# Attention stage: the order of work in every engine's round is rewritten

**Profiler page.** One profiled execution on the slowest core, in us unless ns is written; L12 is line 12 of the kernel. 1 busy time (PEld: TensorE's weight loads), 2 busy tenths in 40 slices (PEclk: granted clock), 3 DMA queues, 4 the chain that ended last, 5 costly groups with the idle time before them and its releaser, 6 DMA issues. The chain is left out here.

```text
span 1495.9 us, 33447 instructions
## 1 busy us (share of the span) xinstructions
PE 1184.5 (79%) x9397; PEld 892.3 (60%) x9399; DVE 962.4 (64%) x2795; ACT 598.9 (40%) x1399; POOL 731.7 (49%) x947
## 2 busy tenths in 40 slices
PE   1688888888888888699899967888885268999871
PEld 1466666666666665366566635766665167888640
DVE  3576677767677775766466635788866595677533
ACT  0255555555555555111244412444452104555310
POOL 4465666666566664001255347654321005555376
PEclk9999899999899999899999968999998558999995
DMA  9544455454555442600133311021000002335325
GB/s 200 125 116 108 114 121 121 108 124 109 117 121 116 110 122 56 241 24 11 28 84 79 69 41 29 22 51 29 15 16 15 29 0 55 79 75 74 61 53 154
DMA packets 120801, 120.55 MB, mean 81 GB/s; under 512 B 21088, under 2 KB 108608, under 8 KB 115744
## 3 DMA queue, kind: packets, MB, share of 16 engines
q1 hardware_dynamic: 111200, 99.84, 26.4%
q0 software_dynamic: 9536, 19.90, 7.3%
HBM read 72.63 MB, written 41.03 MB: 76 GB/s over the span
## 5 line engine op out<-in xcount | busy, mean ns | idle before, releaser
L587 DVE TENSOR_REDUCE neg_max<-s 128x2 f32<-128x512 f32 (+1 forms) x384 | 251.9, 682 | 108.4 <-PE s L303 108.0
L450 ACT ACTIVATE probs<-st 128x512 f32<-128x512 f32 x384 | 221.3, 593 | 186.6 <-PE st L324 178.2
L616 POOL TENSOR_SCALAR_AFFINE_SELECT probs<-probs 128x512 f32<-128x512 f32 x256 | 161.1, 638 | 179.5 <-ACT probs L450 179.1
L1074 POOL DMA_INDIRECT e_xs<-table,e_at x170 | 161.3, 949 | 130.8 <-DVE e_h L1186 58.4
L324 PE MATMUL st<-Qs,Ks 73*128 73x256 bf16 (+1 forms) x1024 | 157.6, 259 | 46.8 <-DMA Qs<-shift_rows 45.6
L303 PE MATMUL s<-Ks,Qs 128*128 128x128 bf16 (+1 forms) x1536 | 162.6, 232 | 39.6 <-DMA Qs<-zeros_bf 38.5
L1132 PE MATMUL e_gb<-e_gu,e_xsT 128*128 x522 | 178.5, 453 | 0.5 <-DVE e_h L1186 0.4
L303 PEld LDWEIGHTS s<-Ks,Qs 128*128 128x128 bf16 (+1 forms) x1536 | 123.6, 105 | 65.1 <-DMA Qs<-zeros_bf 26.2
L1169 ACT ACTIVATE e_gate<-e_gb,e_xs 128x128 f32<-128x128 f32 (+1 forms) x261 | 94.5, 398 | 111.5 <-PE e_gb L1132 111.3
L1180 DVE COPY e_hT<-e_hb 128x256 f32<-128x256 f32 x170 | 72.1, 424 | 82.7 <-PE e_hb L1141 82.7
L345 PE MATMUL o<-probs,V 128*32 128x256 f32 (+1 forms) x2048 | 115.6, 346 | 0.9 <-POOL probs L616 0.9
(11 more groups left out here) (212 smaller groups left out, 2368.0 us busy)
## 6 DMA issues: line engine op xcount, KB each, us to landing
Ks<-k_parts SPq DMA_DIRECT2D x96, 192.0 KB
Qs<-q_parts SPq DMA_DIRECT2D x96, 192.0 KB
e_sorted_y<-e_ys SPq DMA_DIRECT2D x41, 256.0 KB, 2.2
k_parts<-parts SPq DMA_DIRECT2D x32, 192.0 KB, 2.1
q_parts<-parts SPq DMA_DIRECT2D x32, 192.0 KB, 2.4
table<-xn SPq DMA_DIRECT2D x32, 132.0 KB, 2.2
table<-xn SPq DMA_DIRECT2D x8, 528.0 KB, 4.0
q_parts<-parts SPq DMA_DIRECT2D x32, 128.0 KB, 2.3
```

The source lines that it names most:

```text
L450: nc.scalar.activation(probs[g][:, part * 512:(part + 1) * 512], st_bank[i % ST_BANKS][:, :], ACT.Exp, scale=scale).then_inc(exp_done, 1)
L587: nc.vector.tensor_reduce(by_tile[:, t, h1:h1 + nh], s_bank[i % S_BANKS][:, 0:nh * (t + 1) * P].rearrange("p (h k) -> p h k", h=nh), AX.X, ...
L616: nc.gpsimd.affine_select(out=tile, in_=tile, compare_op=ALU.is_ge, fill=0.0, base=0, pattern=[[0, GH], [1, P]], channel_multiplier=-1).th ...
L1074: nc.gpsimd.indirect_dma_start(out=xs[u][:, :], out_offset=None, in_=m.table, in_offset=bass.IndirectOffsetOnAxis(ap=at[c][:, u:u + 1], ax ...
```

**Timings so far.**

- device time, median of 3 runs: 1502.41 us (1500.92 to 1504.66)
- profiled execution: own time: 1497.64 us
- profiled execution: span: 1495.9 us
- granted TensorE clock, whole span: 0.909 of full speed
- 200 to 500 us (inside attention): TensorE busy: 250.34 us of 300
- the same stretch: VectorE, ScalarE, GpSimd busy: 215.42, 168.49, 191.68 us
- the same stretch: DMA engines' busy share, traffic, granted clock: 0.50, 118 GB/s, 0.95

**Computes.**

```python
x = x + _L0_attn_ref(_layernorm(x), W_qkv, b_qkv, W_o, b_o)   # x: 32 sequences x 256 x 128
# in _L0_attn_ref, 16 heads of 8:
scores = einsum('bhqd,bhkd->bhqk', Q, K) / sqrt(8)
attn = softmax(scores + causal, axis=-1)
O = einsum('bhqk,bhkd->bhqd', attn, V)
return O.reshape(b, t, d) @ W_o.T + b_o
```

**Modification.** The pieces of each engine's round become functions of their own, with the same instructions in them, and each round calls them in a new order. SyncE sends half 0's row before xT. In SIDE, "v" and "shift1" change places. GpSimd's cut is called by half and its splits stand between the cuts; the norms of the two tiles are called one at a time; the sum's reciprocal for the routing score is no longer right behind the sum. The maxima's row still goes by two transfers through DRAM.

```diff
-    SIDE = [("v", B), ("shift1", C), ("x2T", R), ("oT", E), ("logits", R), ("onT", E), ("x1T", A),
-            ("shift0", B), ("qk", A), ("proj", E)]
+    SIDE = [("shift1", C), ("v", B), ("x2T", R), ("oT", E), ("logits", R),
+            ("onT", E), ("x1T", A), ("shift0", B), ("qk", A), ("proj", E)]
...
+            if on(j, c, B):
+                send_shift(j, c, B, 0)
             if on(j, c, R):
                 side_data(sp, j, c, "x2T")
                 sp.dma_start(xT[:, bass.ds(b * T, T)], xn2T[:, :]).then_inc(xT_out, 16)
-            if on(j, c, B):
-                send_shift(j, c, B, 0)
```

More of the change, by code:

```diff
@@ L287, in scores @@
         def scores(j, c, i):
+            if not on(j, c, B):
+                return
             b, p, n = seq(j, c, B)
@@ L308, in shifted_scores @@
         def shifted_scores(j, c, i):
+            if not on(j, c, C):
+                return
             b, p, n = seq(j, c, C)
@@ L328, in weigh @@
         def weigh(j, c, lag, g):
+            if not on(j, c, lag):
+                return
             b, p, n = seq(j, c, lag)
@@ L348, in weigh @@
             last.then_inc(pv_done, 1)
-        def iteration(j, c):
[L351 to L424, removed]
@@ new lines, in project_values @@
+        def project_values(j, c):
+            if not on(j, c, B):
+                return
+            dst, filled = fill(j, c, "v")
+            _, p, _ = seq(j, c, B)
+            side_data(pe, j, c + B - A, "x1T")
+            for t in range(TPB):
+                last = nc.tensor.matmul(dst[:, t * D:(t + 1) * D], xn1T[:, p, t * P:(t + 1) * P],
+                                        w.wv[:, :], start=(t == 0), stop=(t == TPB - 1),
+                                        skip_group_check=True)
+            last.then_inc(filled, 1)
@@ new lines, in transpose_norm2, with transpose_outputs @@
+        def transpose_norm2(j, c):
+            if not on(j, c, R):
+                return
+            b, p, n = seq(j, c, R)
+            dst, filled = fill(j, c, "x2T")
+            pe.wait_ge(ln2_out, 2 * b + 2)
+            for t in range(TPB):
+                last = nc.tensor.transpose(dst[:, t * P:(t + 1) * P], xn2[:, t, 0:D], w.ident[:, :])
+            last.then_inc(filled, 1)
+        def transpose_outputs(j, c):
+            if not on(j, c, E):
+                return
+            b, p, n = seq(j, c, E)
+            pe.wait_ge(o_drained, SETS * b + SETS)
+            dst, filled = fill(j, c, "oT")
+            for t in range(TPB):
+                for g in range(SETS):
+                    last = nc.tensor.transpose(dst[:, (SETS * t + g) * P:(SETS * t + g + 1) * P],
+                                               OT[:, p, g, t * P:(t + 1) * P], w.ident[:, :])
+            last.then_inc(filled, 1)
@@ new lines, in router @@
+        def router(j, c):
+            if not on(j, c, R):
+                return
+            dst, filled = fill(j, c, "logits")
+            side_data(pe, j, c, "x2T")
+            for t in range(TPB):
+                last = nc.tensor.matmul(dst[:, t * E0:(t + 1) * E0], xn2T[:, t * P:(t + 1) * P],
+                                        w.router0[:, :], start=(t == 0), stop=(t == TPB - 1),
+                                        skip_group_check=True)
+            last.then_inc(filled, 1)
@@ new lines, in transpose_weighed, with transpose_norm1 @@
+        def transpose_weighed(j, c):
+            if not on(j, c, E):
+                return
+            dst, filled = fill(j, c, "onT")
+            side_data(pe, j, c, "oT")
+            for t in range(TPB):
+                last = nc.tensor.transpose(dst[:, t * P:(t + 1) * P], On[:, t, :], w.ident[:, :])
+            last.then_inc(filled, 1)
+        def transpose_norm1(j, c):
+            if not on(j, c, A):
+                return
+            b, p, n = seq(j, c, A)
+            dst, filled = fill(j, c, "x1T")
+            pe.wait_ge(ln1_out, 2 * b + 2)
+            for t in range(TPB):
+                last = nc.tensor.transpose(dst[:, t * P:(t + 1) * P], xn1[:, t, :], w.ident[:, :])
+            last.then_inc(filled, 1)
@@ new lines, in project_queries_keys @@
+        def project_queries_keys(j, c):
+            if not on(j, c, A):
+                return
+            b, p, n = seq(j, c, A)
+            dst, filled = fill(j, c, "qk")
+            side_data(pe, j, c, "x1T")
+            nc.tensor.matmul(dst[:, 0:T], w.wq[:, :], xn1T[:, p, :], start=True, stop=False,
+                             skip_group_check=True)
+            nc.tensor.matmul(dst[:, T:2 * T], w.wk[:, :], xn1T[:, p, :], start=False, stop=True,
+                             skip_group_check=True).then_inc(filled, 1)
@@ new lines, in project_outputs @@
+        def project_outputs(j, c):
+            if not on(j, c, E):
+                return
+            dst, filled = fill(j, c, "proj")
+            side_data(pe, j, c, "onT")
+            for t in range(TPB):
+                last = nc.tensor.matmul(dst[:, t * D:(t + 1) * D], OnT[:, t * P:(t + 1) * P], w.wo[:, :],
+                                        start=(t == 0), stop=(t == TPB - 1), skip_group_check=True)
+            last.then_inc(filled, 1)
+        def iteration(j, c):
+            scores(j, c, 0)
+            shifted_scores(j, c, 0)
+            scores(j, c, 1)
+            transpose_shift(j, c, C, 1)
+            shifted_scores(j, c, 1)
+            project_values(j, c)
+            scores(j, c, 2)
+            shifted_scores(j, c, 2)
+            scores(j, c, 3)
+            shifted_scores(j, c, 3)
+            weigh(j, c, E, 3)
+            scores(j, c, 4)
+            transpose_norm2(j, c)
+            shifted_scores(j, c, 4)
+            scores(j, c, 5)
+            transpose_outputs(j, c)
+            router(j, c)
+            shifted_scores(j, c, 5)
+            scores(j, c, 6)
+            weigh(j, c, C, 0)
+            transpose_weighed(j, c)
+            transpose_norm1(j, c)
+            shifted_scores(j, c, 6)
+            scores(j, c, 7)
+            shifted_scores(j, c, 7)
+            transpose_shift(j, c, B, 0)
+            project_queries_keys(j, c)
+            scores(j, c, 8)
+            shifted_scores(j, c, 8)
+            project_outputs(j, c)
+            scores(j, c, 9)
+            shifted_scores(j, c, 9)
+            scores(j, c, 10)
+            weigh(j, c, C, 1)
+            shifted_scores(j, c, 10)
+            scores(j, c, 11)
+            shifted_scores(j, c, 11)
+            weigh(j, c, C, 2)
@@ new lines, in copy_norm2, with copy_weighed @@
+        def copy_norm2(j, c):
+            if not on(j, c, R):
+                return
+            b, p, n = seq(j, c, R)
+            src, drained = side_full(act, j, c, "x2T")
+            if on(j, c, R - 1):
+                act.wait_ge(xT_out, 16 * b)
+            nc.scalar.activation(xn2T[:, :], src[:, 0:T], ACT.Copy).then_inc(drained, 1)
+        def copy_weighed(j, c):
+            if not on(j, c, E):
+                return
+            src, drained = side_full(act, j, c, "onT")
+            nc.scalar.activation(OnT[:, :], src[:, 0:T], ACT.Copy).then_inc(drained, 1)
@@ new lines, in copy_norm1, with score_decay @@
+        def copy_norm1(j, c):
+            if not on(j, c, A):
+                return
+            b, p, n = seq(j, c, A)
+            src, drained = side_full(act, j, c, "x1T")
+            nc.scalar.activation(xn1T[:, p, :], src[:, 0:T], ACT.Copy).then_inc(drained, 1)
+        def score_decay(j, c):
+            if not on(j, c, R):
+                return
+            b, p, n = seq(j, c, R)
+            side_data(act, j, c, "logits")
+            nc.scalar.activation(decay[:, 0, :], env.best0[:, bass.ds(2 * b, TPB)], ACT.Exp, scale=-1.0
+                                 ).then_inc(decay_done, 1)
@@ new lines, in copy_queries_keys @@
+        def copy_queries_keys(j, c):
+            if not on(j, c, A):
+                return
+            b, p, n = seq(j, c, A)
+            src, drained = side_full(act, j, c, "qk")
+            need(act, split_step, 4 * b)
+            nc.scalar.activation(qk[:, 0, :], src[:, 0:T], ACT.Identity, bias=w.bq[:, 0:1])
+            nc.scalar.activation(qk[:, 1, :], src[:, T:2 * T], ACT.Identity,
+                                 bias=w.bk[:, 0:1]).then_inc(drained, 1)
+        def iteration(j, c):
+            exponentials(j, c, 0)
+            exponentials(j, c, 1)
+            exponentials(j, c, 2)
+            copy_shift(j, c, C, 1)
+            copy_outputs(j, c, E, 1)
+            copy_norm2(j, c)
+            exponentials(j, c, 3)
+            exponentials(j, c, 4)
+            exponentials(j, c, 5)
+            copy_weighed(j, c)
+            copy_norm1(j, c)
+            exponentials(j, c, 6)
+            copy_shift(j, c, B, 0)
+            exponentials(j, c, 7)
+            score_decay(j, c)
+            copy_queries_keys(j, c)
+            exponentials(j, c, 8)
+            exponentials(j, c, 9)
+            copy_outputs(j, c, C, 0)
+            exponentials(j, c, 10)
```

(207 more changed lines are left out.)

128 lines of the change are left out of this document (12 added, 116 removed).

**Estimate beforehand.** The prediction took a chain of transfers to bound attention's rounds: a later send, less savings on the queue, net 0.2 us a round over about 30 rounds, plus 6 us, giving 1508 us, range 1487 to 1530.

**Effect.** New time over old: 1.0044, so close to no change.

| | before | after |
|---|---|---|
| device time, median of 20 runs | 1501.25 us (1497.31 to 1508.03) | 1508.78 us (1502.49 to 1511.60) |
| profiled execution: own time, span | 1497.64, 1495.9 us | 1508.75, 1507.0 us |
| granted TensorE clock, whole span | 0.909 | 0.886 |
| granted TensorE clock, 200 to 500 us | 0.95 | 0.90 |
| last send of the gather table, near the end of attention | 609.82 us | 614.48 us |

The ratio is 1.0044, with a 95% interval of 1.0031 to 1.0056: slower by 7.5 us. Attention lasts longer than the 560 us given for it above: that is about where its last stack loads are issued, and the last table send follows at 609.82 us.

What follows compares the result with a forecast made beforehand.

Steps and rivals of the forecast that it cites:

- That transfers, not a busy TensorE, set the round: Attention stage: a chain of transfers ends each round of about 17.1 us; packing TensorE better gives nothing by itself.
- The sum that came to 16.4 us: Attention round: legs of the maxima rows' transfer chain added up, said to be nearly the whole 17.1 us round.
- Its leg of 2.6 us: Attention round: from the shifted score matmuls at 316.36 to the second half's row being sent at 318.94.
- The send 0.3 to 0.6 us later: Second half's row: earlier transpose, but ScalarE copies after unit 2's 0.6 us exponential; send 0.3 to 0.6 us later.
- The first half's write ahead of the xT transfer, up to 0.3 us: SyncE's queue: first half's row goes before xT, saving up to 0.3 us between stacks landing and row read.
- the parts written earlier: Parts are split and written earlier, freeing the queue for the second half's row; 0.3 us in the faster case.
- The sum, 0.2 us a round times 30: Attention: net 0.2 us longer a round, over about 30 rounds, plus 6 us for the kernel.
- The way to the other side: Attention rounds 0.3 us shorter, kernel near 1493 us; faster by over 0.3% was given 0.26.
- the 0.3 us allowed for it: Faster case: ScalarE delay only 0.3 us, against 0.3 us saved each by the parts' earlier write and xT swap.

**Why the prediction was right, and which steps of it missed.**

The prediction was 1508 us, for a round 0.2 us longer times 30; measured were 1508.78 us, 7.5 us or 0.44% above the kernel before. It had the direction, the copy as the thing that comes later and the size of its delay. It had not how that delay adds up over the rounds, and that the total came within 1 us is partly luck.

**The main cause of the slowdown.** In each round the row maxima of a sequence's second half of heads are transposed by TensorE, copied by ScalarE and sent to DRAM by SyncE. ScalarE's copy of the second half's row of maxima now stands behind the exponential of the third score unit (unit 2), and TensorE makes that unit behind the value projection. The copy ends on average 0.64 us later in the round (3.42 instead of 2.78 us after the round's first shifted score matmul), and the send to DRAM that follows 0.49 us later, ahead of which the next stack loads can't go. Shown: with the copy alone moved ahead of that exponential the changed kernel took 1502.18 us (ratio to the kernel before 1.0005, 0.9983 to 1.0026); with the value projection alone moved back to the head of TensorE's round 1503.00 us (1.0011, 0.9990 to 1.0033; the changed kernel has 1.0031 to 1.0056). Each gives back most of the loss, so the rest of the new order comes to little. GpSimd's last split moved ahead of its last cut, which leaves the copy in its place, gave nothing (1508.19 us). That the loss goes by way of the later send is argued from the traces: in the first ten rounds, where the send mostly follows the copy directly, the changed kernel and the two variants of it that leave the copy late need 168.3 to 169.4 us, and the kernel before and the two variants with an earlier copy 164.1 to 165.8 us. That is one execution of each, and an unusually long one of the kernel before with only SyncE's order changed needed 168.5 us as well.

**That transfers, not a busy TensorE, set the round.** Half right. One 0.25 us copy moved by one place on ScalarE, with TensorE's order untouched, was worth 6.6 us, which a busy TensorE doesn't explain. The sum that came to 16.4 us doesn't show it, though: it ran from one send of the second half's row to the next, so it had to close, and it measured that round. Its leg of 2.6 us from the first shifted score matmul to the send belonged to a short round; the mean of 16 rounds is 3.32 us, and that of the whole round 17.09. The first half's row, which is sent behind the stack loads, took 5.2 to 6.7 us from send to read in the changed kernel between 200 and 500 us, the second half's row, with no stack loads ahead, 1.4 to 1.8 us. The Trainium skill, "DMA: Bandwidth & Descriptors", section "Queues, rings and completion order", says that each DMA engine takes the descriptors of a ring in their order; these times are in line with that. What the step left out is that one leg, from the first shifted score matmul to the send, is a race of other engines. SyncE sends the next sequence's bf16 parts ahead of the row, and in the kernel before these sends waited for GpSimd's last split in 17 of 17 rounds between 200 and 500 us. In the changed one ScalarE's copy ends the leg in the rounds where TensorE's clock is low (8 of 16) and the parts' sends in the others. This would explain that, in the old order, the first half's send moved ahead of the xT transfer shortened its leg by 0.3 us and the kernel by nothing (1502.17 us, ratio 0.9998).

**The send 0.3 to 0.6 us later.** Right in size (0.49 us), wrong in its make-up. At the full clock the copy is only 0.13 us later (2.51 to 2.64 us after the first shifted score matmul), since the earlier transpose pays for the exponential. The rest comes from rounds at whose head TensorE's clock is at 1.2 GHz: there the copy ends at 4.16 us against 3.8 before, and there are 8 of 16 such rounds instead of 3. The granted clock of 200 to 500 us is 0.90 instead of 0.95. The prediction had no term for the clock. The fall alone isn't the cost: with the value projection first it was still 0.90 and the time was back. What the falls cost where a chain of TensorE work stands before the send wasn't measured by itself.

**The first half's write ahead of the xT transfer, up to 0.3 us, and the parts written earlier.** The first is right as a leg (from the first stack load to the read of that row 9.71 us instead of 10.05); whether it reaches the total depends on the kernel: nothing in the old order, and with it undone in the changed kernel 1512.65 us, whose interval (1.0052 to 1.0112) just touches the changed kernel's. The parts' sends ended 0.18 us earlier in the round, and the leg behind the send was 0.10 us shorter.

**The sum, 0.2 us a round times 30.** This is the step that missed. In 16 rounds between 215 and 490 us the mean round went from 17.09 to 17.12 us, 0.03 and not 0.2. In the two profiled executions 4.7 us are there at the last send of the gather table, at the end of attention. They don't come evenly: 2.5 us are gathered in the first ten rounds, 0.06 us in the next 21, and 1.9 us in the last ones. In the first rounds, where the send mostly follows the copy directly, it came 0.42 us later (3.65 instead of 3.23 us after the first shifted score matmul) and the mean of 8 rounds went from 17.36 to 17.58 us; in the middle ones the shorter leg behind the send makes up for its delay. The other 6.4 us of the spans' difference lie behind attention, where the instructions are the same in both; that they belong to the change isn't shown. The same comparison with the profiled execution before gives between 2.3 and 6.8 us there for the six kernels of the experiments, without regard to their order. So the right total rests in part on where the executions fall, and only the direction of the loss and what the copy's place has to do with it are shown by experiment.

**The way to the other side, a round 0.3 us shorter and 1493 us.** It didn't happen, although the new place of the first half's send gave its 0.3 us as a leg: the send came 0.49 us later, more than the 0.3 us allowed for it.

**What to carry to other kernels.**

When a small transfer stands at the head of a chain of transfers, ask of each engine in the round what stands in front of the instruction that feeds it, and give that instruction its place first. One exponential of 0.6 us ahead of a 0.25 us copy cost 6.6 us in one order of this kernel and 31 us in another, where TensorE's next use of the same PSUM bank waited for the copy too. Look at the first and the last rounds by themselves: here the middle of the stage, 21 rounds, showed nothing of a loss that its first ten rounds had. And take a queue's wait apart by what it sends next: the line for the copy mixed two rows, of which one mattered. Price the pieces before such a send at both clocks of TensorE, if the rounds have idle time at their head.

**What was not expected of the hardware.**

In the changed kernel TensorE's clock fell at the head of nearly every second round, where the round's idle time lies (8 of 16 rounds between 215 and 490 us): pairs of the same matmuls took 0.39 us in one round and 0.61 in the next. In the one looked at TensorE had waited 2.0 us for the stacks and 1.3 us for the row before it. In 200 to 500 us its waits for the stacks went from 9.2 to 21.9 us with the change, those for the row from 24.2 to 22.0 us. That the longer idle time brings the falls is not shown. With the values projected first the two waits were 14.6 and 15.7 us, together less than in the kernel before (30.3 against 33.4), and the granted clock was 0.90 all the same. What makes the clock fall more often stays open.
